# A graph kernel's setup rearranged: two row fetches under way, the last statistics inside the histogram loop

## The chip, the cores and the metric

The kernel runs on one core of one Trainium2 chip. The metric is the device time of one execution in microseconds (us); the median of three runs of the kernel before is 1979.74 us (1979.61 to 1981.22).

## What is computed

3125 nodes with 768 values each pass through two layers. Layer 0 is a residual of two graph convolutions, layer 1 a residual of a graph attention with 12 heads, each behind a normalization of the rows. The 50,000 edges arrive sorted by destination.

```python
edge_index = jnp.stack([src, dst])
h = jnp.maximum(_layernorm(x, axis=-1), 0.0)
x = x + _L0_gnn_ref(h, edge_index, W1, b1, W2, b2)      # two gcn_conv, relu between
h = jnp.maximum(_layernorm(x, axis=-1), 0.0)
x = x + _L1_gnn_ref(h, W_fc, attn_l, attn_r, W_res, src, dst)
# gcn_conv: deg = number of edges into a node + 1; out[dst] += (x @ W.T)[src] * rsqrt(deg[src] * deg[dst])
```

So before the first convolution the kernel needs each node's in-degree, the mean and variance of each row of x, and, for every tile of 128 destination nodes, a table of the source rows that its edges read. That is what the setup makes, and the change touches nothing else.

## The kernel before

The nodes lie in 25 tiles of 128 rows (`nodes`, all resident in SBUF); the last tile has 53 rows. Each engine has its own program, and semaphores order them. The setup is one block (lines 241 to 579), the first convolution starts behind a barrier of all engines at its end.

**Loads.** SyncE issues on one queue, in this order: the destinations for the histogram (L246, L247), the two edge arrays for packing (L248, L249: 125 partitions of 400 values each), x in five groups of five tiles (L253, semaphores `s_x[0]` to `s_x[4]`), the last group's tile of 53 rows by itself (L255, also `s_x[4]`, so that this one reaches 32 when both have landed), and then three stores to the DRAM array `packed` (L257 to L259).

**Histogram (in-degrees).** VectorE turns 14 columns of destinations at a time into two one-hot tiles, `lo_hot` and `hi_hot` (L357), in two buffers; TensorE multiplies them with 14 small matmuls per step into `ps_h` (L514). A step's one-hots can be made once the step two before it is done on TensorE (`s_hdone`). There are 28 steps in 14 rounds of two. A closing matmul (L516) and one that turns a small constant table (L519, `ps_c`) follow.

**Statistics of x.** ScalarE takes them for the first 20 tiles (L567, L569). VectorE takes them for the last five (`XG`), two halves each: ten `bn_stats` (L362) behind the whole histogram loop, after a wait for `s_x[4]`, then five `bn_aggr` (L365). It then copies `place` (L370, behind L519), takes `counts` out of PSUM (L375), and gives ScalarE what it needs to normalize and store the 25 tiles (L578, stores L263 to `table1`).

**Units.** From `counts` on, VectorE and TensorE pass small tiles back and forth (L393 to L463) until each group of edges ("quad") knows its first edge; `row_i` (L453) holds the offsets of the rows of `packed`. One of these steps multiplies by `of_batch` (L533), a table of 0 and 1 that GpSimd makes with a memset (L293) and an affine_select (L311) among its other constants at the start.

**Row fetches.** The 25 quads here, 12 to a pair, make three pairs. For each pair GpSimd copies two columns of offsets to `row_slot` (L329), issues two indirect DMAs (L335), TensorE transposes the rows (L547, `u_cols`), and VectorE decodes them (L474 to L502). GpSimd begins a pair when TensorE has turned the pair before (`u_cols`) and VectorE has passed the first stage of the pair two before (`u_done`). `rows` and the PSUM tile have two places each, `row_slot` has one, and one semaphore `u_rows` counts all fetches.

SyncE writes the decoded units out (L271, L272); behind that comes the barrier, and L680 is SyncE's first instruction behind it.

Of the kernel before, what the change touches and what calls it, by code (L numbers as in the profile page):

```python
# [26 lines left out]
HSTEP = 14  # L27
HCOLS = -(-(-(-E // P)) // (2 * HSTEP)) * 2 * HSTEP
HFULL = E // P
HREST = E - HFULL * P  # L30
XG = 5
# [8 lines left out]
US = P // UD  # L40
CPU = 4
UC = CPU + 1
# [6 lines left out]
QB = 6  # L49
# [3 lines left out]
UR = QB * US * UC  # L53
# [16 lines left out]
def gnn_kernel(nc, x, src, dst, w1t, b1, w2t, b2, wfc, wfct, attn_lt, attn_rt, wrest, out):  # L70
    ctx = ExitStack()

    def sb(stack, name, shape, dt=F32):
        return stack.enter_context(nc.sbuf_tensor(name, shape, dt))
# [4 lines left out]
    def sem(stack, name):  # L79
        return stack.enter_context(nc.semaphore(name))  # L80
# [11 lines left out]
    with ctx:  # L92
# [28 lines left out]
        with ExitStack() as st:  # L121
# [63 lines left out]
            share_b = sb(st, "share_b", [P, QCAP, US])  # L185
            row_e = sb(st, "row_e", [UR, NB])
            row_i = sb(st, "row_i", [UR, NB], I32)
            row_slot = sb(st, "row_slot", [UR, 2], I32)
            pairs_i = sb(st, "pairs_i", [1, 2], I32)
            rows = sb(st, "rows", [UR, 2, 2, P + 1])  # L190
            both_i = sb(st, "both_i", [P, 2 * QB, US, UC], I32)
# [36 lines left out]
            u_stored = sem(st, "u_stored")  # L228
            u_step = sem(st, "u_step")
            u_pe = sem(st, "u_pe")  # L230
            u_slot = sem(st, "u_slot")
            u_done = sem(st, "u_done")
            u_dec = sem(st, "u_dec")
            u_rows = sem(st, "u_rows")
            u_cols = sem(st, "u_cols")
            FILL = 4
            POOL = 5
            ZERO = 5
            CONST = 10
            STAGES = 5  # L240
            with nc.Block() as block:
# [34 lines left out]
                def _(eng):  # L276
# [13 lines left out]
                                      pattern=[[1, NT]], channel_multiplier=-1).then_inc(u_zero, 1)  # L290
                    eng.memset(cum[:, :], 1.0).then_inc(u_zero, 1)
                    eng.memset(by_place[:, :, :, :], 0.0).then_inc(u_zero, 1)
                    eng.memset(of_batch[:, :, :], 0.0).then_inc(u_zero, 1)  # L293
                    eng.memset(ones[:, :], 1.0).then_inc(u_const, 1)
                    eng.memset(ones_b[:, :], 1.0).then_inc(u_const, 1)
                    eng.iota(posn[:, :, :], pattern=[[0, US], [P, UC]], base=0, channel_multiplier=1, allow_small_or_imprecise_dtypes=True).then_inc(u_const, 1)
# [11 lines left out]

                    eng.affine_select(out=by_place[:, :, :, :], in_=by_place[:, :, :, :], compare_op=ALU.not_equal, fill=1.0, base=-1,
                                      pattern=[[0, QB], [-1, US], [0, UC]], channel_multiplier=1).then_inc(u_zero, 1)  # L310
                    eng.affine_select(out=of_batch[:, :, :], in_=of_batch[:, :, :], compare_op=ALU.not_equal, fill=1.0, base=0,  # L311
                                      pattern=[[-QB, NB], [-1, QB], [0, US * UC]], channel_multiplier=1).then_inc(u_zero, 1)
                    eng.wait_ge(u_zero, ZERO + 4)
                    eng.affine_select(out=by_place[:, :, :, :], in_=by_place[:, :, :, :], compare_op=ALU.not_equal, fill=1.0, base=-(US + 1) - 10 * CPU,
                                      pattern=[[0, QB], [0, US], [10, UC]], channel_multiplier=1).then_inc(u_zero, 1)
                    eng.wait_ge(u_zero, ZERO + 5)
                    eng.iota(by_place[0:1, :, :, :], pattern=[[0, QB], [0, US], [P, UC]], base=FRONT - 1, channel_multiplier=0, allow_small_or_imprecise_dtypes=True).then_inc(u_zero, 1)
                    eng.wait_ge(u_zero, ZERO + 6)
                    eng.sem_inc(u_const, 2)

                    eng.wait_ge(u_stored, 48)
                    eng.wait_ge(u_step, 4)
                    pairs = eng.value_load(pairs_i[0:1, 0:1], min_val=1, max_val=QCAP // (2 * QB))
                    eng.wait_ge(u_step, 6)
                    with eng.Fori(0, pairs) as i:
                        eng.wait_ge(u_cols, i + 1)
                        eng.sem_inc(passed, 1)
                        eng.wait_ge(u_done, i + 1)
                        eng.tensor_copy(row_slot[:, :], row_i[:, ds(i * 2, 2)]).then_inc(u_slot, 1)  # L329
                        eng.wait_ge(u_slot, i + 1)  # L330
                        eng.sem_inc(passed, 1)

                        def fetch(b):
                            for k in range(2):
                                eng.indirect_dma_start(out=rows[:, b, k, :], out_offset=None, in_=packed.rearrange("(a c) -> a c", a=1),  # L335
                                                       in_offset=bass.IndirectOffsetOnAxis(ap=row_slot[:, k:k + 1], axis=1)).then_inc(u_rows, 16)
                        with eng.If(eng.snap(i % 2) < 1):
                            fetch(0)
                        with eng.Else():
                            fetch(1)  # L340

                @block.vector
                def _(eng):
# [6 lines left out]
                    eng.wait_ge(u_loaded, 32)  # L350
                    eng.scalar_tensor_tensor(out=pack_f[:, :], in0=pack_d[:, :], scalar=float(1 << SHIFT), in1=pack_s[:, :], op0=ALU.mult, op1=ALU.add).then_inc(u_packed, 1)
                    eng.wait_ge(s_pool, POOL)
                    with eng.Fori(0, HCOLS // HSTEP // 2) as i:
                        for par in range(2):
                            eng.wait_ge(s_hdone, i * 2 + par + 1)
                            for hot_, numbers, n, given in ((lo_hot, lo_iota, PH, lo), (hi_hot, hi_iota, 2 * NT, hi)):
                                eng.tensor_tensor(hot_[:, par, :, :], numbers[:, :, :],  # L357
                                                  given[:, ds((i * 2 + par) * HSTEP, HSTEP)].unsqueeze(1).to_broadcast([P, n, HSTEP]), ALU.is_equal).then_inc(s_lo, 1)
                    eng.wait_ge(s_x[NT // XG - 1], 32)
                    for j in range(XG):  # L360
                        for h in range(2):
                            last = eng.bn_stats(stats[:, j, h, :], nodes[:, NA + j, h * D // 2:(h + 1) * D // 2])  # L362
                    link(last)
                    for j in range(XG):
                        last = eng.bn_aggr(mv[:, j, :], stats[:, j, :, :])  # L365
                    link(last)
# [101 lines left out]
                    with eng.Fori(0, pairs) as i:  # L468
# [1 line left out]
                        n0 = i * STAGES + 1  # L470
                        quads = [P, 2 * QB, US]
                        eng.wait_ge(u_dec, n0)
                        eng.wait_ge(u_cols, i + 2)
                        eng.tensor_copy(both_i[:, :, :, :].rearrange("p q s c -> p (q s c)"), ps_cols[:, :].rearrange("p (b c) -> p b c", b=2)[:, ds(eng.snap(i % 2), 1), 0:2 * UR].rearrange("p b c -> p (b c)"))  # L474
                        eng.tensor_copy(row_d[:, :, :], rows[:, ds(eng.snap(i % 2), 1), :, :].rearrange("p a k c -> p (a k) c"))
                        eng.tensor_tensor(out_u[:, :, :, 0:CPU], posn[:, :, 0:CPU].unsqueeze(1).to_broadcast([P, 2 * QB, US, CPU]),
# [26 lines left out]

                @block.tensor
                def _(eng):
                    eng.sem_inc(u_cols, 1)
                    eng.wait_ge(s_fill, FILL)
                    eng.sem_inc(s_hdone, 1)
                    eng.matmul(ps_h[:, 0:2 * NT], zeros_b[:, :], zeros_b[:, 0:2 * NT], start=True, stop=True).then_inc(s_hdone, 1)
# [18 lines left out]

                    eng.wait_ge(u_step, 3)
                    eng.matmul(ps_h[0:QCAP, 64:64 + 4 * US + 1], owner[:, :], of_tile[:, :], start=True, stop=True).then_inc(u_pe, 1)  # L530
                    eng.wait_ge(u_step, 5)
                    for b in range(NB):
                        last = eng.matmul(ps_r[0:UR, b * 4 * US:(b + 1) * 4 * US], of_batch[:, b, :], parts[:, :, :].rearrange("p v s -> p (v s)"), start=True, stop=True, skip_group_check=True)  # L533
# [6 lines left out]

                    pairs = eng.value_load(pairs_i[0:1, 0:1], min_val=1, max_val=QCAP // (2 * QB))
                    with eng.Fori(0, pairs) as i:
                        eng.wait_ge(u_rows, i * 32 + 32)
                        eng.sem_inc(passed, 1)
                        def turn(b):
                            for k in range(2):
                                last = eng.transpose(ps_cols[:, b * 512 + k * UR:b * 512 + (k + 1) * UR], rows[:, b, k, 1:P + 1], ident[0:UR, 0:UR])  # L547
                            last.then_inc(u_cols, 1)
                        with eng.If(eng.snap(i % 2) < 1):
                            turn(0)  # L550
                        with eng.Else():
                            turn(1)

                @block.scalar
                def _(eng):
                    eng.sem_inc(u_done, 2)
                    eng.wait_ge(s_pool, POOL)
                    for g in range(NA // XG):
                        eng.wait_ge(s_x[g], 16)
                        for k in range(2 * XG):  # L560
                            j = g * XG + k % XG
                            n = 2 * g * XG + k

                            if n > 1:
                                eng.wait_ge(s_stat, n - 1)
                            if k < XG:
                                eng.activation(junk[:, n % 2, :], nodes[:, j, :], ACT.Copy, scale=-1.0 / D, accum_out=neg_mean[:, j:j + 1]).then_inc(s_stat, 1)  # L567
                            else:
                                eng.activation(junk[:, n % 2, :], nodes[:, j, :], ACT.Square, bias=neg_mean[:, j:j + 1], accum_out=squares[:, j:j + 1]).then_inc(s_stat, 1)  # L569
                    eng.wait_ge(s_stat, 2 * NA)  # L570
                    eng.activation(std[:, 0:NA], squares[:, :], ACT.Sqrt, bias=eps[:, 0:1], scale=1.0 / D).then_inc(s_sqrt, 1)
                    eng.wait_ge(s_var, 1)
                    eng.activation(std[:, NA:NT], std[:, NA:NT], ACT.Sqrt).then_inc(s_sqrt, 1)
                    eng.wait_ge(s_var, 2)
                    eng.activation(dinv[:, :], dinv[:, :], ACT.Sqrt).then_inc(s_sqrt, 1)
                    eng.wait_ge(s_scale, 1)
                    with eng.Fori(0, NT) as j:
                        eng.activation(nodes[:, ds(j, 1), :], nodes[:, ds(j, 1), :], ACT.Relu, bias=bi[:, ds(j, 1)],  # L578
                                       scale=sc[:, ds(j, 1)]).then_inc(s_row, 1)
# [1060 lines left out]
```

## Time and profile before

| | |
|---|---|
| median of three runs | 1979.74 us |
| profiled execution, its own time | 1983.46 us |
| its span (first to last instruction) | 1981.7 us |
| busy: TensorE / VectorE / ScalarE / GpSimd | 1358.8 / 1120.8 / 736.4 / 1228.5 us |
| DMA over the span | 585.41 MB, 295 GB/s |
| setup block (first instruction to SyncE's first one behind the barrier) | 110.31 us |
| mean granted TensorE clock | 0.865 of full speed |

The profile is that of one execution, 3.72 us longer than the median of the runs. Times of day in it count from the first instruction. In the timeline rows below, the first number is an instruction's start, the second its duration (for merged rows, from the first start to the last end), and the bracket says how long the engine sat idle before it and what ended that. The rows of stretches give the length, the busy time of each engine with its number of instructions, the granted clock, the share of the sixteen DMA engines that was busy, and the rate.

### The profile page before, as it was taken

Reading aid. Unit: us, or ns where it says so; the run is one execution under the profiler, and the core shown is the slowest. Engines: PE = TensorE matmul, PEld = TensorE weight load, DVE = VectorE, ACT = ScalarE, POOL = GpSimd, SP = SyncE. Lnnn points to the kernel's source line nnn. Section 1 sums busy time; section 2 is a strip of 40 time slices with the busy share of each in tenths; the row PEclk is TensorE's granted clock in tenths of the full one; section 3 lists DMA queues with packets and bytes.
Section 4 is the critical chain, followed back from the end, with each engine's and each line's share of the span. In section 5 each row is a group of like instructions: output and inputs, shape, how many; then the busy total and the mean of one; then the engine's idle time right before and its main releaser. Section 6 shows DMA issues by size and latency. Waiting matters only on the chain. (4 is left out here: it accounts for less than half of the span.)

```text
span 1981.7 us, 43730 instructions
## 1 busy us (share of the span) xinstructions
PE 1358.8 (69%) x13579; PEld 888.8 (45%) x13580; DVE 1120.8 (57%) x2035; ACT 736.4 (37%) x2248; POOL 1228.5 (62%) x1297
## 2 busy tenths in 40 slices
PE   6427777778877667886878778663666666666664
PEld 6314444444544334444445444552444444444443
DVE  6624444544544345555455555443787788778882
ACT  6501111111111100100010010553788888888886
POOL 3147777777777277777777773007667677666640
PEclk9978998998899979889898998896787788787776
DMA  5589999999999499999999994459899999999961
GB/s 210 208 219 355 332 336 330 330 335 330 332 334 331 139 333 325 334 325 322 324 327 337 329 326 159 183 233 325 294 322 338 322 336 337 325 321 321 327 235 38
DMA packets 139351, 585.41 MB, mean 295 GB/s; under 512 B 29847, under 2 KB 31983, under 8 KB 139305
## 3 DMA queue, kind: packets, MB, share of 16 engines
q0 software_dynamic: 100272, 497.49, 71.6%
q1 hardware_dynamic: 31923, 67.91, 9.6%
q10 hardware_dynamic: 7110, 19.43, 2.7%
q8 instruction: 24, 0.39, 0.1%
q14 instruction: 22, 0.18, 0.0%
HBM read 534.62 MB, written 50.12 MB: 295 GB/s over the span
## 5 line engine op out<-in xcount | busy, mean ns | idle before, releaser
L651 POOL DMA_INDIRECT ring_c<-table,slot_c x834 | 797.9, 957 | 310.8 <-issue 288.6
L1212 POOL DMA_INDIRECT ring<-table,slot x417 | 406.1, 974 | 178.8 <-issue 111.2
L687 ACT ACTIVATE slot_c<-units 128x8 int32 (+1 forms) x104 | 21.7, 210 | 858.0 <-DMA ring_c<-table,slot_c 811.0
L1349 ACT ACTIVATE ring<-ring,weight x1200 | 293.0, 335 | 0.6
L1454 PE MATMUL ps_acc<-ring,hot_f 128*32 128x195 f32 x3136 | 191.6, 397 | 118.0 <-DVE ring L1590 104.4
L799 DVE TENSOR_TENSOR hots<-iota,units 128x256 f32<-128x256 bf16 x102 | 43.4, 427 | 379.9 <-PE ps_sum0a L752 125.2
L1590 DVE TENSOR_TENSOR ring<-ring,ps_w 128x3120 f32 x73 | 248.0, 3398 | 16.9 <-ACT ps_w L1337 16.9
L781 PE MATMUL ps_yb<-weights,sum_tb 128*128 128x512 f32 (+1 forms) x600 | 201.9, 493 | 2.4 <-DVE nodes L841 2.4
L781 PE MATMUL ps_ya<-weights,sum_ta 128*128 128x512 f32 (+1 forms) x600 | 199.2, 488 | 2.4 <-DVE nodes L837 2.4
L1454 PEld LDWEIGHTS ps_acc<-ring,hot_f 128*32 128x32 f32 x3136 | 107.2, 128 | 187.1 <-DVE ring L1590 127.1
L781 PEld LDWEIGHTS ps_yb<-weights,sum_tb 128*128 128x128 f32 x600 | 116.3, 194 | 85.1 <-issue 76.9
L781 PEld LDWEIGHTS ps_ya<-weights,sum_ta 128*128 128x128 f32 x600 | 115.2, 192 | 83.6 <-issue 75.3
L752 PE MATMUL ps_sum0a<-ring_c,hots 128*32 128x192 f32 x1600 | 85.3, 363 | 81.8 <-DMA ring_c<-table,slot_c 81.8
L1323 ACT ACTIVATE ps_n<-o_g 32x192 f32<-32x192 f32 x400 | 129.7, 324 | 8.4 <-DVE nodes L1534 4.1
L752 PE MATMUL ps_sum0b<-ring_c,hots 128*32 128x192 f32 x1600 | 85.8, 365 | 65.0 <-DMA ring_c<-table,slot_c 65.0
L752 PE MATMUL ps_sum1b<-ring_c,hots 128*32 128x192 f32 x1536 | 86.9, 379 | 61.7 <-DMA ring_c<-table,slot_c 61.6
L752 PE MATMUL ps_sum1a<-ring_c,hots 128*32 128x192 f32 x1536 | 84.9, 374 | 55.8 <-DMA ring_c<-table,slot_c 55.8
L752 PEld LDWEIGHTS ps_sum0a<-ring_c,hots 128*32 128x32 f32 x1600 | 57.1, 119 | 107.8 <-issue 81.7
L752 PEld LDWEIGHTS ps_sum0b<-ring_c,hots 128*32 128x32 f32 x1600 | 57.7, 120 | 90.2 <-issue 73.2
L752 PEld LDWEIGHTS ps_sum1b<-ring_c,hots 128*32 128x32 f32 x1536 | 56.9, 123 | 88.7 <-issue 74.2
L752 PEld LDWEIGHTS ps_sum1a<-ring_c,hots 128*32 128x32 f32 x1536 | 57.3, 122 | 81.2 <-issue 69.2
L1381 PE MATMUL ps_n<-wres_b,turned_g 128*128 128x128 f32 x300 | 63.4, 391 | 34.2 <-ACT ps_n L1323 19.4
(279 smaller groups left out, 1944.2 us busy)
## 6 DMA issues: line engine op xcount, KB each, us to landing
ring_c<-table,slot_c POOLq DMA_INDIRECT x834, 5.3
table<-ft SPq DMA_DIRECT2D x25, 396.0 KB, 2.6
table<-nodes SPq DMA_DIRECT2D x25, 384.0 KB, 3.3
table<-nodes ACTq DMA_DIRECT2D x25, 384.0 KB
turned_table<-h_t SPq DMA_DIRECT2D x25, 384.0 KB, 2.3
turned_g<-turned_table SPq DMA_DIRECT2D x25, 384.0 KB
nodes<-in_x ACTq DMA_DIRECT2D x24, 384.0 KB
out_x<-nodes SPq DMA_DIRECT2D x24, 384.0 KB
```

The costliest lines, as they stand in the source:

```text
L651: eng.indirect_dma_start(out=ring[:, t * QH + k, :], out_offset=None, in_=table, in_offset=bass.IndirectOffsetOnAxis(ap=slot[t][:, k:k + 1 ...
L687: eng.activation(slot[t][:, :], units[:, ds(q, 1), t * QH:(t + 1) * QH + t].rearrange("p a c -> p (a c)"), ACT.Copy).then_inc(slot_ready[t ...
L752: last = eng.matmul(block_of(par, s, g), hot, rows[:, g * GB:(g + 1) * GB], start=start, stop=True, skip_group_check=True)
L781: last = eng.matmul(ps_y[:, c0:c0 + n], sum_t[:, k, :], w[:, k, c0:c0 + n], start=(k == 0), stop=(k == KB - 1))
L799: eng.tensor_tensor(hots[k][:, :, :].rearrange("p (s c) d -> p s c d", c=CPU), iota0[:, :].unsqueeze(1).unsqueeze(2).to_broadcast([P, 2, C ...
L1212: eng.indirect_dma_start(out=ring[:, b * RB + at * FROW:b * RB + (at + 1) * FROW], out_offset=None, in_=table3, in_offset=bass.IndirectOff ...
L1323: last = eng.activation(ps_n[s * UD:(s + 1) * UD, c0:c0 + GN], o[g * UD:(g + 1) * UD, s, :], ACT.Copy)
L1349: last = eng.activation(head, head, ACT.Copy, scale=weight[:, c, h:h + 1])
L1381: last = eng.matmul(ps_n[:, c0:c0 + P], turned[:, k * P:(k + 1) * P], wres_b[:, :], start=False, stop=True, skip_group_check=True)
L1454: last = eng.matmul(acc_of(s, g), hot_f[:, c, s * UD:(s + 1) * UD], ring[:, x0 + g * GW:x0 + (g + 1) * GW], start=False, stop=True, skip_g ...
L1590: eng.tensor_tensor(mine, mine, given_w[:, 0:CPU, s * H:(s + 1) * H].unsqueeze(3).to_broadcast([P, CPU, H, FH]), ALU.mult).then_inc(scaled ...
```

## The change

Four edits, all in the setup.

1. GpSimd no longer waits for `u_cols` before a pair's fetch. `row_slot` has two places, and each parity of pairs has a semaphore of its own (`u_rows[0]`, `u_rows[1]`). VectorE's `u_done` is the only wait left.
2. `of_batch` is made behind a wait for `s_counts`, that is when the histogram is done, and no longer among the first constants. TensorE waits for it (`u_zero`) before L533.
3. The ten `bn_stats` stand inside the last ten of the 14 histogram rounds, one behind the second step of each. The wait for `s_x[4]` stands before these ten rounds, so behind the first four.
4. Semaphore counts follow (`s_var`, `u_zero`, `u_cols`).

```diff
-            row_slot = sb(st, "row_slot", [UR, 2], I32)
+            row_slot = sb(st, "row_slot", [UR, 2, 2], I32)
...
-            u_rows = sem(st, "u_rows")
+            u_rows = [sem(st, f"u_rows{b}") for b in range(2)]
...
-                    eng.memset(of_batch[:, :, :], 0.0).then_inc(u_zero, 1)
...
+                    eng.sem_inc(u_const, 2)
+                    eng.wait_ge(s_counts, 1)
+                    eng.memset(of_batch[:, :, :], 0.0).then_inc(u_zero, 1)
+                    eng.wait_ge(u_zero, ZERO + 6)
                     eng.affine_select(out=of_batch[:, :, :], in_=of_batch[:, :, :], compare_op=ALU.not_equal, fill=1.0, base=0,
                                       pattern=[[-QB, NB], [-1, QB], [0, US * UC]], channel_multiplier=1).then_inc(u_zero, 1)
...
                     with eng.Fori(0, pairs) as i:
-                        eng.wait_ge(u_cols, i + 1)
-                        eng.sem_inc(passed, 1)
                         eng.wait_ge(u_done, i + 1)
-                        eng.tensor_copy(row_slot[:, :], row_i[:, ds(i * 2, 2)]).then_inc(u_slot, 1)
-                        eng.wait_ge(u_slot, i + 1)
+                        eng.tensor_copy(row_slot[:, ds(eng.snap(i % 2), 1), :].rearrange("p a k -> p (a k)"), row_i[:, ds(i * 2, 2)]).then_inc(u_zero, 1)
+                        eng.wait_ge(u_zero, i + (ZERO + 8))
...
-                                                       in_offset=bass.IndirectOffsetOnAxis(ap=row_slot[:, k:k + 1], axis=1)).then_inc(u_rows, 16)
+                                                       in_offset=bass.IndirectOffsetOnAxis(ap=row_slot[:, b, k:k + 1], axis=1)).then_inc(u_rows[b], 16)
...
+                    steps_of = HCOLS // HSTEP // 2
+                    with eng.Fori(0, steps_of - 2 * XG) as i:
+                        make_hots(i)
                     eng.wait_ge(s_x[NT // XG - 1], 32)
-                    for j in range(XG):
-                        for h in range(2):
-                            last = eng.bn_stats(stats[:, j, h, :], nodes[:, NA + j, h * D // 2:(h + 1) * D // 2])
-                    link(last)
+                    by_half = nodes[:, :, :].rearrange("p t (h d) -> p (t h) d", h=2)
+                    with eng.Fori(0, 2 * XG) as i:
+                        make_hots(i + (steps_of - 2 * XG))
+                        eng.bn_stats(stats[:, :, :, :].rearrange("p t h s -> p (t h) s")[:, ds(i, 1), :].rearrange("p a s -> p (a s)"),
+                                     by_half[:, ds(i + 2 * NA, 1), :].rearrange("p a d -> p (a d)")).then_inc(s_var, 1)
+                    eng.wait_ge(s_var, 2 * XG)
...
+                    eng.wait_ge(u_zero, ZERO + 7)
                     eng.wait_ge(u_step, 5)
...
                     with eng.Fori(0, pairs) as i:
-                        eng.wait_ge(u_rows, i * 32 + 32)
-                        eng.sem_inc(passed, 1)
                         def turn(b):
+                            eng.wait_ge(u_rows[b], i * 16 + 32 - 16 * b)
+                            eng.sem_inc(passed, 1)
```

How the instructions stand, at three places. A row gives the line, the operation with its output and inputs, the shape, and the semaphores that it waits for.

VectorE at the end of the histogram, before:

```order
L357 ISA [waits s_hdone]
L357 TENSOR_TENSOR lo_hot<-lo_iota,lo 128x896
L357 REGISTER_ALU
L357 TENSOR_TENSOR hi_hot<-hi_iota,hi 128x700
L353 REGISTER_ALU
L353 COMPARE_AND_BRANCH
L362 BN_STATS stats<-nodes 128x6 [waits s_x4]
L362 BN_STATS stats<-nodes 128x6 x9
L365 BN_AGGR mv<-stats 128x2 [waits s_dve]
```

The same place now, from the end of the first loop (four rounds) on:

```order
L359 COMPARE_AND_BRANCH
L363 UNCONDITIONAL_BRANCH [waits s_x4]
L363 ISA
L356 ISA [waits s_hdone]
L356 TENSOR_TENSOR lo_hot<-lo_iota,lo 128x896
L356 REGISTER_ALU
L356 TENSOR_TENSOR hi_hot<-hi_iota,hi 128x700
...
L365 BN_STATS stats<-nodes 128x6
L363 REGISTER_ALU
L363 COMPARE_AND_BRANCH
L369 BN_AGGR mv<-stats 128x2 [waits s_var]
```

The wait for `s_x4` stood behind all 28 steps and now stands before the ninth; a round's second pair of one-hots is left out of the rows.

GpSimd around `of_batch`, before:

```order
L292 MEMSET by_place 8x120
L293 MEMSET of_batch 120x2400
L294 MEMSET ones 128x128
...
L309 AFFINE_SELECT by_place<-by_place 8x120
L311 AFFINE_SELECT of_batch<-of_batch 120x2400
L314 AFFINE_SELECT by_place<-by_place 8x120 [waits u_zero]
```

GpSimd now:

```order
L307 AFFINE_SELECT by_place<-by_place 8x120
L310 AFFINE_SELECT by_place<-by_place 8x120 [waits u_zero]
L313 IOTA by_place 1x120 [waits u_zero]
L317 MEMSET of_batch 120x2400 [waits u_zero,s_counts]
L319 AFFINE_SELECT of_batch<-of_batch 120x2400 [waits u_zero]
L324 TENSOR_LOAD pairs_i [waits u_step,u_stored]
```

Both instructions on `of_batch` moved behind every other constant and behind the histogram.

GpSimd's fetch loop, before:

```order
L329 ISA [waits u_cols,u_done]
L329 COPY row_slot<-row_i 120x2
L337 REGISTER_ALU [waits u_slot]
L337 COMPARE_AND_BRANCH
L335 DMA rows<-packed,row_slot 120x129 x2
```

GpSimd's fetch loop now:

```order
L328 ISA [waits u_done]
L328 REGISTER_ALU
L328 COPY row_slot<-row_i 120x2
L329 REGISTER_ALU
L336 COMPARE_AND_BRANCH [waits u_zero]
L334 DMA rows<-packed,row_slot 120x129 x2
```

The wait for TensorE's transposes (`u_cols`) is gone; that for VectorE's first stage (`u_done`) is left.

## Rows read from the trace of the kernel before

**Rows 1.** The timeline, SyncE: its first instruction behind the setup's barrier.

```profile
110.31 0.34 SPq L680 DMA_DIRECT2D weights<-in_w1t  x1
```

**Rows 2.** The timeline, TensorE: the histogram's matmuls and the one behind them.

```profile
12.39 1.88 PE L514 MATMUL ps_h<-hi_hot,lo_hot 128*64 128x50 bf16 x14 [9.45 <-DVE hi_hot L357]
16.97 44.78 PE L514 MATMUL ps_h<-hi_hot,lo_hot 128*64 128x50 bf16 x378 [2.71 <-DVE hi_hot L357]
...
61.84 0.57 PE L519 MATMUL ps_c<-ident,by_place 8*120 8x8 f32 x2
```

**Rows 3.** The timeline, VectorE: two casts, two makings of one-hots.

```profile
7.50 0.41 DVE L348 CAST lo<-lo_i 128x392 bf16<-128x392 int32 x1
7.95 2.80 DVE L349 CAST hi<-hi_i 128x392 bf16<-128x392 int32 x1
...
12.25 4.05 DVE L357 TENSOR_TENSOR lo_hot<-lo_iota,lo 128x896 bf16<-128x896 bf16 x1
...
20.65 0.63 DVE L357 TENSOR_TENSOR lo_hot<-lo_iota,lo 128x896 bf16<-128x896 bf16 x1 [0.59 <-PE ps_h L514]
```

**Rows 4.** The timeline, GpSimd: the two instructions on `of_batch`.

```profile
8.10 2.09 POOL L293 MEMSET of_batch<- 120x2400 bf16 x1
...
12.72 3.13 POOL L311 TENSOR_SCALAR_AFFINE_SELECT of_batch<-of_batch 120x2400 bf16<-120x2400 bf16 x1
```

**Rows 5.** Stretches: length, busy time by engine, granted clock, DMA share, GB/s.

```profile
10.00:30.75 20.75, 15.65 (x131) 15.50 (x132) 15.48 (x23) 15.43 (x34) 7.12 (x15) 1.00 1.03 402
31.50:34.75 3.25, 3.25 (x30) 3.25 (x30) 2.07 (x5) 3.25 (x7) 0.00 (x0) 1.00 0.32 122
35.00:39.25 4.25, 4.25 (x38) 4.25 (x38) 2.58 (x5) 4.25 (x12) 0.00 (x0) 1.00 0.06 25
39.25:41.25 2.00, 2.00 (x19) 2.00 (x19) 1.41 (x4) 2.00 (x5) 0.00 (x0) 1.00 0.06 23
```

**Rows 6.** DMA issues of SyncE from 17 to 30 us: line, count, KB each.

```profile
packed<-pack_f SPq DMA_DIRECT2D x1, 195.3 KB
nodes<-in_x SPq DMA_DIRECT2D x1, 159.0 KB
```

**Rows 7.** The timeline, SyncE: when the load of the last tile of x was issued.

```profile
18.11 0.37 SPq L255 DMA_DIRECT2D nodes<-in_x  x1
```

**Rows 8.** The timeline, VectorE: from the last statistics to the row offsets.

```profile
59.57 4.69 DVE L362 BATCH_NORM_STATS2 stats<-nodes 128x6 f32<-128x384 f32 x10
...
64.91 0.16 DVE L370 COPY place<-ps_c 120x8 f32<-120x8 f32 x1
...
65.29 0.37 DVE L375 COPY counts<-ps_h 64x25 f32<-64x25 f32 x2
...
67.85 0.15 DVE L396 TENSOR_SCALAR over_m<-of_tile 25x4 f32<-25x4 f32 x1
...
78.53 0.24 DVE L453 TENSOR_SCALAR row_i<-row_e,place 120x20 int32<-120x20 f32 x1
```

**Rows 9.** The timeline, GpSimd and TensorE: fetches of the first two pairs.

```profile
82.24 0.99 POOL L335 DMA_INDIRECT rows<-packed,row_slot  x1 [0.31 <-issue]
88.21 0.19 POOL L329 COPY row_slot<-row_i 120x2 int32 x1 [4.98 <-PE ps_cols L547]
...
90.81 1.22 POOL L335 DMA_INDIRECT rows<-packed,row_slot  x1 [0.30 <-issue]
...
96.12 0.66 PE L547 MATMUL ps_cols<-ident,rows 120*128 120x120 f32 x2 [8.19 <-DMA rows<-packed,row_slot]
```

**Rows 10.** The timeline, VectorE: first and last instruction of decoding, pairs one to three.

```profile
88.16 0.41 DVE L474 CAST both_i<-ps_cols 128x240 int32 x1 [4.70 <-PE ps_cols L547]
...
93.15 0.18 DVE L502 TENSOR_TENSOR units<-src_h 128x12 f32 x1
96.99 0.41 DVE L474 CAST both_i<-ps_cols 128x240 int32 x1 [3.67 <-PE ps_cols L547]
...
108.42 0.18 DVE L502 TENSOR_TENSOR units<-src_h 128x12 f32 x1
```

More of the change, by code:

```diff
@@ L230, in gnn_kernel @@
             u_pe = sem(st, "u_pe")
-            u_slot = sem(st, "u_slot")
             u_done = sem(st, "u_done")
             u_dec = sem(st, "u_dec")
-            u_rows = sem(st, "u_rows")
+            u_rows = [sem(st, f"u_rows{b}") for b in range(2)]
             u_cols = sem(st, "u_cols")
@@ L237, in gnn_kernel @@
             POOL = 5
-            ZERO = 5
+            ZERO = 4
             CONST = 10
@@ L310, in _ @@
                                       pattern=[[0, QB], [-1, US], [0, UC]], channel_multiplier=1).then_inc(u_zero, 1)
+                    eng.wait_ge(u_zero, ZERO + 3)
+                    eng.affine_select(out=by_place[:, :, :, :], in_=by_place[:, :, :, :], compare_op=ALU.not_equal, fill=1.0, base=-(US + 1) - 10 * CPU,
+                                      pattern=[[0, QB], [0, US], [10, UC]], channel_multiplier=1).then_inc(u_zero, 1)
+                    eng.wait_ge(u_zero, ZERO + 4)
+                    eng.iota(by_place[0:1, :, :, :], pattern=[[0, QB], [0, US], [P, UC]], base=FRONT - 1, channel_multiplier=0, allow_small_or_imprecise_dtypes=True).then_inc(u_zero, 1)
+                    eng.wait_ge(u_zero, ZERO + 5)
+                    eng.sem_inc(u_const, 2)
+                    eng.wait_ge(s_counts, 1)
+                    eng.memset(of_batch[:, :, :], 0.0).then_inc(u_zero, 1)
+                    eng.wait_ge(u_zero, ZERO + 6)
                     eng.affine_select(out=of_batch[:, :, :], in_=of_batch[:, :, :], compare_op=ALU.not_equal, fill=1.0, base=0,
                                       pattern=[[-QB, NB], [-1, QB], [0, US * UC]], channel_multiplier=1).then_inc(u_zero, 1)
[L313 to L319, printed above, removed]
                     eng.wait_ge(u_stored, 48)
@@ L352, in _, with make_hots @@
                     eng.wait_ge(s_pool, POOL)
-                    with eng.Fori(0, HCOLS // HSTEP // 2) as i:
+                    def make_hots(i):
                         for par in range(2):
@@ L472, in _ @@
                         eng.wait_ge(u_dec, n0)
-                        eng.wait_ge(u_cols, i + 2)
+                        eng.wait_ge(u_cols, i + 1)
                         eng.tensor_copy(both_i[:, :, :, :].rearrange("p q s c -> p (q s c)"), ps_cols[:, :].rearrange("p (b c) -> p b c", b=2)[:, ds(eng.snap(i % 2), 1), 0:2 * UR].rearrange("p b c -> p (b c)"))
@@ L505, in _ @@
                 def _(eng):
-                    eng.sem_inc(u_cols, 1)
                     eng.wait_ge(s_fill, FILL)
@@ L571, in _ @@
                     eng.activation(std[:, 0:NA], squares[:, :], ACT.Sqrt, bias=eps[:, 0:1], scale=1.0 / D).then_inc(s_sqrt, 1)
-                    eng.wait_ge(s_var, 1)
+                    eng.wait_ge(s_var, 2 * XG + 1)
                     eng.activation(std[:, NA:NT], std[:, NA:NT], ACT.Sqrt).then_inc(s_sqrt, 1)
-                    eng.wait_ge(s_var, 2)
+                    eng.wait_ge(s_var, 2 * XG + 2)
                     eng.activation(dinv[:, :], dinv[:, :], ACT.Sqrt).then_inc(s_sqrt, 1)
```

## The prediction

> **What bounds the kernel now.** I read the timeline of the setup engine by engine first, since the change touches nothing behind the setup's barrier, which SyncE passes at 110.31 us [rows 1]. What the setup gains or loses by then moves the whole of the rest, which I take as unchanged. Then I followed the setup's own chain. Up to 61.75 us it is the histogram on TensorE: one step of 14 matmuls, a stall, and then 27 steps without a gap in 44.78 us, 1.66 us each [rows 2]. VectorE is not the limit there: in each step it sits idle for 0.59 us until TensorE frees a buffer [rows 3]. From 61.75 us the chain is VectorE's: ten bn_stats, until 64.26 us, the copy of `place`, and `counts` at 65.29 us [rows 8]. From there 13.24 us of small steps lead to `row_i` at 78.53 us [rows 8], and three fetches with their decoding end at 108.60 us [rows 10]. Last I read the rate of DMA by stretches, since the change puts a wait for x into the histogram [rows 5].
>
> **The wait for x (edit 3).** VectorE now waits for all of the last group of x behind 8 steps. Before, nobody showed when that group lands, since the wait stood at 59.57 us and cost nothing. So it has to be read from the DMA rows. Until 30.75 us the engines move 402 GB/s at full share; from 31.50 to 34.75 us 0.32 of them are busy at 122 GB/s, about five engines of 25 GB/s; from 35.00 to 39.25 us the share is 0.06, one engine of sixteen, at 25 GB/s; then 23 GB/s until 41.25 us [rows 5]. What does one engine carry for so long? Late on the queue are the 159.0 KB of the last tile of x, 53 rows, issued at 18.11 us, and behind it the store of 195.3 KB [rows 6, 7]. If the tile runs on one engine, its 163 thousand bytes at 25 GB/s take 6.5 us. If the store runs on five, a fifth of it, 40 thousand bytes, fits the last 2.00 us at 23 GB/s (46 thousand), on the same engine. Then the tile occupies 32.8 to 39.25 us, and the group has landed at about 39.6 us (some tenths for the last write and the signal, an estimate). The other reading is that the store holds that engine and x is in when the five engines stop, at about 35 us; 200 thousand bytes at 25 GB/s would take 8 us, so the store had to begin there at 33 us. I take 39.6, because the tile was issued first and the step from 25 to 23 GB/s fits the change of transfer.
>
> The Trainium skill ("DMA: Bandwidth & Descriptors", section "Why a DMA increments its semaphore by 16 and not by 1") says that a DMA issued from SyncE is split over the largest number of engines up to 16 that divides its slowest dimension: one for 53 rows, five for 125. By that rule the reading with 39.6 is the right one and the sum stays at +8.4; by the other reading it would be +3.7. The 0.32 and the 0.06 of the trace agree with it.
>
> What it costs: TensorE finishes eight steps and stands still. VectorE resumes at 39.6; one step's one-hots take 1.65 - 0.59 = 1.06 us, where 1.65 is the distance of two steps [rows 3]. TensorE resumes at 40.7. Twenty steps are left, 20 x 1.66 = 33.2 us, so it ends at 73.9 us instead of 61.75: **+12.2 us**. A pause itself costs TensorE little: after 9.45 idle us the first step took 1.88 us, 0.2 more, and the granted clock is 1.00 in every stretch shown [rows 2, 5].
>
> **The statistics inside the loop (edit 3).** Ten bn_stats take 4.69 us, 0.47 each [rows 8]; one stands in each round, which has two idle times of 0.59 us [rows 3]. I cost them at nothing; if nothing hid them it would be up to 4.7 us. What they no longer do is stand behind the histogram. Before, `counts` came 65.29 - 61.75 = 3.54 us behind the last step. Now VectorE waits for L519, which ends 62.41 - 61.75 = 0.66 us behind it, plus a tenth for the signal, plus 0.38 us from `place` to `counts` [rows 2, 8]: 1.14 us. **-2.4 us**.
>
> **`of_batch` later (edit 2).** At the start it held VectorE: beside the memset of 2.09 us a cast took 2.80 us, where its like took 0.41; beside the affine_select of 3.13 us a making of one-hots took 4.05 us, where others take 0.63 [rows 3, 4]. Freeing that brings steps forward (step 1 would follow step 0 at once and not after 2.71 idle us [rows 2]), but all of it now lies in front of the wait for x and is worth nothing. In the new place the two run beside the small steps behind `counts`: the memset from about 0.6 to 2.7 us after `counts` begins, the affine_select from there to 5.9. If `over_m`, 2.56 us behind `counts` [rows 8], is the first instruction held, it goes on at 5.9: **+3.4 us** on the way to `row_i`, which equals the 3.42 us by which the one-hots were held. Ends: 0, if small instructions slip through, as no row shows them beside such a neighbour; 5.2 us, both instructions whole. TensorE needs `of_batch` at L533, behind the steps that are held, so it is ready by then.
>
> **Two fetches under way (edit 1).** Decoding a pair takes 93.33 - 88.16 = 5.17 us; the second starts at 96.99 because TensorE waited 8.19 us for its rows [rows 9, 10]. Now GpSimd goes on behind the first pair's second DMA, at 83.23 us. From copy to second issue takes 90.81 - 88.21 = 2.60 us, and from there to the rows 96.12 - 90.81 = 5.31 us [rows 9]: rows at about 91.3 us, turned by 92, before VectorE is free at 93.3. The third pair is released by the first of the five stages of the first decoding, about a quarter of 5.17 us in: 89.4 us, an estimate. Its rows come 2.60 + 5.31 us later, at 97.4, turned at 98.1, and VectorE is free at 98.5. So three decodings stand end to end, 88.16 + 15.5 = 103.7 us instead of 108.60: **-4.8 us**, with a tenth lost between them. Ends: 0 and -4.9. One `row_slot` copy more in flight costs nothing; the removed wait has no one behind it on GpSimd but the next fetch. TensorE's waits keep their place.
>
> **Sum.** +12.2 - 2.4 + 3.4 - 4.8 = **+8.4 us**. The stores of the tiles (25 of them) move with the histogram too, but end before the last decoding, as before. The profiled execution took 1983.46 us, so its like would take 1991.9; it lies 3.7 us above the median of the runs, against which the result is read: 1979.7 + 8.4 = **1988.1 us**.
>
> **Rivals.**
> 1. Faster: x is in when the ninth step asks. All other steps then count: step 1 starts at 14.05 and not 16.97 us (-2.9), -2.4, +3.4, -4.8, together -6.7, 1973.0 us. The point from which it decides: every microsecond that the group lands earlier takes one off, so landing before 39.6 - 8.4 = 31.2 us makes the kernel faster. For it speaks that most bytes of x have moved at 30.75 us; against it the five and the one engine still at work behind that [rows 5]. Chance 0.11.
> 2. x in at 34.9 us (the store holds the one engine): +3.7, 1983.4 us. For it the size of the store; against it the order of issue [rows 6, 7]. Chance 0.07.
> 3. `of_batch` holds nobody: +5.0, 1984.7 us. For it the tiny instructions of that chain, which may need little; against it the 4.05 and the 2.80 [rows 3]. Chance 0.16.
> 4. The fetches do not overlap (the change does not do what it says): all terms but the -4.8 stay, +13.2, 1992.9 us. For it, that GpSimd issues them one behind the other; against it the 4.98 us that it sat idle for `u_cols` [rows 9]. Chance 0.05.
>
> **How the numbers follow.** The forecast, with `of_batch` holding VectorE by 3.4 to 5.2 us (+8.4 to +10.2), has 0.61. The range goes from 1983.0 to 1992.0: it takes in rival 2, rival 3, both ends of `of_batch`, and leaves out rivals 1 and 4. A measurement of this kernel can tell about 0.2%, 4.0 us, from no change. Faster by more: rival 1, 0.11. Within: rival 2 and a small part of rival 3, 0.09. Slower by more: the rest, 0.80.
>
> **What would show it.** In the profile of the changed kernel: TensorE's row of matmuls broken behind the eighth step with an idle time of about 15 us, and VectorE's ninth making of one-hots at 39 to 40 us, released by a DMA of x; from there no gap to about 74 us; `counts` within 1.5 us of the last step; GpSimd's memset and affine_select beside VectorE's small steps, one of which lasts some 3 us; three decodings 5.2 us apart; SyncE behind the barrier at about 118.7 us. No gap in TensorE's row, or one that ends before 31 us, makes the forecast wrong in sign; a gap that ends at 35 us is rival 2.

## The result and the profile after

The changed kernel took 1992.49 us in the median of ten runs (1988.71 to 1996.54), the kernel before 1980.2 us beside it (1978.29 to 1986.47). The ratio is 1.0058, 95% interval 1.0045 to 1.0071: slower by 11.5 us (8.9 to 14.1). The profiled execution of after took 1990.11 us, with a span of 1988.2 us.

First, where the difference lies. SyncE's row behind the setup's barrier, which stood at 110.31 us [rows 1], in the timeline of after:

```profile
120.73 1.79 SPq L684 DMA_DIRECT2D weights<-in_w1t  x4
```

The setup is 10.42 us longer, which lies within the interval. Behind the barrier the two profiled executions differ by 3.9 us the other way (1867.5 against 1871.4 us), which is less than the 8 us by which single runs of the kernel before differ from each other.

TensorE in after, timeline: the matmuls of the histogram, and the transposes of the fetched rows.

```profile
12.29 13.43 PE L517 MATMUL ps_h<-hi_hot,lo_hot 128*64 128x50 bf16 x112 [9.34 <-DVE hi_hot L356]
41.39 33.23 PE L517 MATMUL ps_h<-hi_hot,lo_hot 128*64 128x50 bf16 x280 [15.68 <-DVE hi_hot L356]
...
101.69 0.63 PE L551 MATMUL ps_cols<-ident,rows 120*128 120x120 f32 x2 [5.25 <-DMA rows<-packed,row_slot]
105.15 0.63 PE L551 MATMUL ps_cols<-ident,rows 120*128 120x120 f32 x2 [2.83 <-DMA rows<-packed,row_slot]
111.60 0.63 PE L551 MATMUL ps_cols<-ident,rows 120*128 120x120 f32 x2 [5.81 <-DMA rows<-packed,row_slot]
```

The row that was unbroken from 16.97 to 61.75 us [rows 2] is broken behind 112 matmuls, eight steps, and TensorE stands still for 15.68 us. Then it does the other 20 steps in 33.23 us, 1.66 each as ever. VectorE's timeline says what it waited for, and where the later terms went:

```profile
40.28 0.62 DVE L356 TENSOR_TENSOR lo_hot<-lo_iota,lo 128x896 bf16<-128x896 bf16 x1 [16.66 <-DMA nodes<-in_x]
...
46.04 0.55 DVE L365 BATCH_NORM_STATS2 stats<-nodes  x1
46.72 0.62 DVE L356 TENSOR_TENSOR lo_hot<-lo_iota,lo 128x896 bf16<-128x896 bf16 x1
...
75.69 0.37 DVE L379 COPY counts<-ps_h 64x25 f32<-64x25 f32 x2
76.21 2.10 DVE L382 TENSOR_SCALAR dinv<-counts 128x25 f32<-128x25 f32 x1
76.30 2.01 DVE L384 RECIPROCAL std<-std 128x25 f32<-128x25 f32 x1
78.67 0.32 DVE L386 RECIPROCAL dinv<-dinv 128x25 f32<-128x25 f32 x1 [0.36 <-ACT dinv L579]
79.02 2.55 DVE L387 TENSOR_TENSOR sc<-std,dinv 128x25 f32<-128x25 f32 x1
...
82.53 0.15 DVE L400 TENSOR_SCALAR over_m<-of_tile 25x4 f32<-25x4 f32 x1
...
93.32 0.24 DVE L457 TENSOR_SCALAR row_i<-row_e,place 120x20 int32<-120x20 f32 x1
...
102.56 0.41 DVE L478 CAST both_i<-ps_cols 128x240 int32 x1 [4.30 <-PE ps_cols L551]
...
108.23 0.41 DVE L478 CAST both_i<-ps_cols 128x240 int32 x1 [0.51 <-DVE units L506]
...
113.86 0.41 DVE L478 CAST both_i<-ps_cols 128x240 int32 x1 [0.48 <-DVE units L506]
...
118.83 0.18 DVE L506 TENSOR_TENSOR units<-src_h 128x12 f32 x1
```

The ninth pair of one-hots waits for the load of x until 40.28 us. A `bn_stats` of 0.55 us then fills one of the two idle times of each round. `counts` comes 1.07 us behind the last step, and behind it `dinv` lasts 2.10 us and `sc` 2.55, where each took 0.18 before. (The reciprocal of `std`, begun right behind `dinv`, took 2.01 us and ended with it; before, it took 0.31.) GpSimd's timeline shows what runs beside these two, and when the fetches begin:

```profile
76.18 2.10 POOL L317 MEMSET of_batch<- 120x2400 bf16 x1 [64.48 <-DVEq L381]
78.43 3.13 POOL L319 TENSOR_SCALAR_AFFINE_SELECT of_batch<-of_batch 120x2400 bf16<-120x2400 bf16 x1 [0.15 <-POOL of_batch L317]
...
97.95 0.19 POOL L328 COPY row_slot<-row_i  x1
...
104.08 0.20 POOL L328 COPY row_slot<-row_i  x1 [2.63 <-DVEq L486]
```

`dinv` ends within 0.03 us of the memset, `sc` within 0.02 us of the affine_select. The second fetch now starts 4.6 us ahead of the first decoding, not together with it [rows 9, 10]. Last, the stretches of after that answer to [rows 5] (same columns):

```profile
31.50:34.75 3.25, 0.00 (x0) 0.00 (x0) 0.00 (x0) 3.25 (x7) 0.00 (x0) 1.00 0.32 124
35.00:39.25 4.25, 0.00 (x0) 0.00 (x0) 0.00 (x0) 4.25 (x11) 0.00 (x0) 1.00 0.06 26
39.25:41.25 2.00, 0.00 (x0) 0.00 (x0) 0.97 (x2) 2.00 (x5) 0.00 (x0) 1.00 0.06 23
```

DMA did what it did before; only now VectorE waits for it, and TensorE for VectorE: both are at 0.00 in the first two stretches.

The setup's 10.42 us by terms, read from these rows and from those of before:

| stretch of the setup | before | after | change | forecast |
|---|---|---|---|---|
| up to the last step of the histogram | 61.75 | 74.62 | +12.87 | +12.2 |
| from there to `counts` | 3.54 | 1.07 | -2.47 | -2.4 |
| `counts` to `row_i` | 13.24 | 17.63 | +4.39 | +3.4 |
| `row_i` to the first decoding | 9.63 | 9.24 | -0.39 | with the next |
| three decodings, first start to last end | 20.44 | 16.45 | -3.99 | -4.8 |
| last decoding to the barrier | 1.71 | 1.72 | 0.01 | 0 |

### The profile page after: what moved, and what is told of

The parts are those of the page before. It is cut to its first block and busy times, and to the rows that moved or that the text cites. A ratio compares the mean times of both kernels' runs of the same rounds, so it can differ in the third digit from the quotient of the medians.

```text
span 1988.2 us, 43751 instructions
## 1 busy us (share of the span) xinstructions
PE 1345.5 (68%) x13579; PEld 884.6 (44%) x13580; DVE 1120.5 (56%) x2035; ACT 736.3 (37%) x2248; POOL 1226.4 (62%) x1297
## 5 line engine op out<-in xcount | busy, mean ns | idle before, releaser
L1458 PE MATMUL ps_acc<-ring,hot_f 128*32 128x195 f32 x3136 | 186.6, 389 | 115.6 <-DVE ring L1594 100.8
L756 PE MATMUL ps_sum1b<-ring_c,hots 128*32 128x192 f32 x1536 | 82.8, 366 | 59.8 <-DMA ring_c<-table,slot_c 59.8
L756 PE MATMUL ps_sum1a<-ring_c,hots 128*32 128x192 f32 x1536 | 80.3, 358 | 60.0 <-DMA ring_c<-table,slot_c 60.0
```

Source lines behind the costliest of these rows:

```text
L756: last = eng.matmul(block_of(par, s, g), hot, rows[:, g * GB:(g + 1) * GB], start=start, stop=True, skip_group_check=True)
L1458: last = eng.matmul(acc_of(s, g), hot_f[:, c, s * UD:(s + 1) * UD], ring[:, x0 + g * GW:x0 + (g + 1) * GW], start=False, stop=True, skip_g ...
```

## The experiments

Eight kernels, each timed in five rounds beside the kernel before on the same chip. The table puts the change of the setup (from the one profile of each, against 110.31 us) beside the change of the time (interval of the ratio times the median of before, 1980.77 us for the first four and 1982.54 us for the rest).

| kernel | setup ends, us | change of the setup | median, us | ratio, 95% interval | change of the time, us |
|---|---|---|---|---|---|
| e1: last tile's load in two | 115.97 | +5.7 | 1989.74 | 1.0040, 1.0026 to 1.0053 | +5.1 to +10.5 |
| e2: wait five rounds later | 104.99 | -5.3 | 1975.68 | 0.9975, 0.9964 to 0.9986 | -7.1 to -2.8 |
| e3: `of_batch` early | 117.09 | +6.8 | 1986.64 | 1.0037, 1.0021 to 1.0054 | +4.2 to +10.7 |
| e4: edit 1 alone | 106.01 | -4.3 | 1976.88 | 0.9983, 0.9969 to 0.9997 | -6.1 to -0.6 |
| e5: edit 3 undone | 107.35 | -3.0 | 1978.70 | 0.9979, 0.9970 to 0.9989 | -5.9 to -2.2 |
| e6: e2, `of_batch` early | 103.47 | -6.8 | 1974.58 | 0.9961, 0.9946 to 0.9976 | -10.7 to -4.8 |
| e7: e2, `of_batch` in pieces | 100.50 | -9.8 | 1971.19 | 0.9945, 0.9930 to 0.9960 | -13.9 to -7.9 |
| e8: e2, memset early | 102.82 | -7.5 | 1975.65 | 0.9961, 0.9945 to 0.9976 | -10.9 to -4.8 |

In each the setup's change lies within the interval of the time's, which fits the reading that what the setup gains or loses moves the rest whole. The setups come from one profile each, and in these the histogram's first step starts anywhere from 12.03 us (e7) to 12.62 us (e2), so half a microsecond between two setups says nothing by itself.

**e1, is it the tile of 53 rows?** After, with the load of that tile split into 48 and 5 rows.

```diff
-                            eng.dma_start(nodes[0:r1 - r0 - full * P, g * XG + full, :], x[r0 + full * P:r1, :]).then_inc(s_x[g], 16)
+                            for a0, a1 in ((0, 48), (48, LAST)):
+                                eng.dma_start(nodes[a0:a1, g * XG + full, :], x[r0 + full * P + a0:r0 + full * P + a1, :]).then_inc(s_x[g], 16)
...
-                    eng.wait_ge(s_x[NT // XG - 1], 32)
+                    eng.wait_ge(s_x[NT // XG - 1], 48)
```

> The changed kernel, with the load of the last tile of x (53 rows) cut into one of 48 and one of 5 rows. My theory: the 53 rows run on one DMA engine and land last, so VectorE's wait for x (until 40.28 us in the changed kernel) ends at about 34 to 35 us, when the five late engines are done; the histogram ends some 5.5 to 6 us earlier, SyncE passes the barrier at about 115 us and not 120.7, and the time is about 6 us below the changed kernel's: +5 to +6 us against the kernel before. Rival (the store of 195.3 KB holds that engine, or the whole queue is late): the wait still ends at 40 us and the time is the changed kernel's, +11 to +12 us.

VectorE's timeline in e1, the ninth pair of one-hots:

```profile
35.65 0.63 DVE L357 TENSOR_TENSOR lo_hot<-lo_iota,lo 128x896 bf16<-128x896 bf16 x1 [11.84 <-DMA nodes<-in_x]
```

The wait ends 4.63 us earlier than in after, and the setup 4.76 us earlier, where 5.5 to 6 were expected. And the late stretch of DMA, at a share of 0.06 in before and after, is empty (same columns as [rows 5]):

```profile
39.25:41.25 2.00, 2.00 (x19) 2.00 (x19) 1.41 (x4) 2.00 (x6) 0.00 (x0) 1.00 0.00 0
```

The same bytes in another split land earlier, so it is this tile that ran on the one engine, and not the store behind it. (SyncE issued the store earlier in e1 too, at 24.05 and not 29.26 us, so the empty stretch alone could be read as the store's. The wait can't: it is for x, and with the store on that engine x would have been in at about 35 us in after, not at 40.28.)

**e2, is it the place of the wait?** After, with the wait for x behind nine rounds and a `bn_stats` behind each step of the last five.

```diff
-                    with eng.Fori(0, steps_of - 2 * XG) as i:
+                    with eng.Fori(0, steps_of - XG) as i:
                         make_hots(i)
...
-                    with eng.Fori(0, 2 * XG) as i:
+                    with eng.Fori(0, XG) as i:
+                        def half(par):
...
+                        make_hots(i + (steps_of - XG), half)
```

> The changed kernel, with the wait for x behind nine rounds instead of four, and the ten bn_stats in the last five rounds, one behind each step. My theory (the loss is where the wait stands, not the statistics in the loop): no gap in TensorE's row, its 28 steps end at about 58.6 us (12.3 + 28 x 1.65), 16 us earlier than in the changed kernel; SyncE passes the barrier at about 104.7 us: 5 to 6 us faster than before, ratio 0.997. Rival (bn_stats in the loop delay TensorE by what they take): 4.7 us later, about the time of before.

TensorE's timeline in e2, the whole histogram in one row:

```profile
12.62 46.42 PE L520 MATMUL ps_h<-hi_hot,lo_hot 128*64 128x50 bf16 x392 [9.68 <-DVE hi_hot L356]
```

No gap, at 1.66 us a step, with the statistics inside; they cost nothing there. The sign of the change turns over with nothing moved but the wait and these ten instructions. `row_i` still comes 17.84 us behind `counts`: the loss to `of_batch` is as in after.

**e3, what does `of_batch` cost where it now stands?** After, with its memset and affine_select back among the first constants.

```diff
+                    eng.memset(of_batch[:, :, :], 0.0).then_inc(u_zero, 1)
                     eng.memset(ones[:, :], 1.0).then_inc(u_const, 1)
...
-                    eng.wait_ge(s_counts, 1)
-                    eng.memset(of_batch[:, :, :], 0.0).then_inc(u_zero, 1)
```

> The changed kernel, with of_batch's memset and affine_select back among the first constants. My theory: they hold VectorE at the start again, but that lies in front of the wait for x and changes nothing there; dinv and sc behind counts are held no longer, so row_i comes 13.2 us and not 17.6 us behind counts: barrier at about 116.3 us, 4.4 us below the changed kernel, +7 us against before. Rival (of_batch's place costs nothing, the steps behind counts are slow for another reason): row_i still 17.6 us behind counts, time as the changed kernel.

`counts` to `row_i` takes 13.34 us (before 13.24, after 17.63): the whole 4.3 us comes back. The one-hots of 4.05 us and the 2.71 us of stall behind the first step come back too, but ahead of the wait for x, where they cost nothing. That wait ends at 40.80 us here, half a microsecond later than in after, so the setup is 3.64 us shorter and not 4.3.

**e4, edit 1 by itself.** The kernel before with edit 1 and nothing else.

```diff
-                        eng.wait_ge(u_cols, i + 1)
-                        eng.sem_inc(passed, 1)
                         eng.wait_ge(u_done, i + 1)
...
-                        eng.wait_ge(u_rows, i * 32 + 32)
+                            eng.wait_ge(u_rows[b], i * 16 + 32 - 16 * b)
```

> The kernel before with edit 1 alone (two fetches under way). My theory: the three decodings stand end to end with about 0.5 us between two of them, 16.4 us instead of 20.4 from the first to the end of the last; barrier at about 106 us, 4 to 4.4 us faster than before, ratio 0.998. Rival (the fetches slow each other down, or the stores of the tiles delay them): less than 2 us.

VectorE's timeline in e4, the first instruction of each decoding and the last of the third:

```profile
87.86 0.41 DVE L471 CAST both_i<-ps_cols 128x240 int32 x1 [4.32 <-PE ps_cols L544]
...
93.51 0.41 DVE L471 CAST both_i<-ps_cols 128x240 int32 x1 [0.50 <-DVE units L499]
...
99.13 0.41 DVE L471 CAST both_i<-ps_cols 128x240 int32 x1 [0.48 <-DVE units L499]
...
104.11 0.18 DVE L499 TENSOR_TENSOR units<-src_h 128x12 f32 x1
```

Three decodings in 16.43 us, and the first one 0.30 us earlier: 4.3 us, as in after. The gap of half a microsecond between decodings is there too.

**e5, edits 1 and 2 without edit 3.** After, with the statistics and the wait for x behind the whole loop, as in the kernel before.

```diff
-                    with eng.Fori(0, 2 * XG) as i:
-                        make_hots(i + (steps_of - 2 * XG))
-                        eng.bn_stats(stats[:, :, :, :].rearrange("p t h s -> p (t h) s")[:, ds(i, 1), :].rearrange("p a s -> p (a s)"),
...
+                    for j in range(XG):
+                        for h in range(2):
+                            last = eng.bn_stats(stats[:, j, h, :], nodes[:, NA + j, h * D // 2:(h + 1) * D // 2])
```

> The changed kernel with edit 3 undone: the ten bn_stats behind the whole histogram again, edits 1 and 2 kept. My theory: no gap in TensorE's row, which ends at about 58.6 us; counts 3.5 us behind it and not 1.1; row_i 17.6 us behind counts as in the changed kernel; barrier at about 107.2 us, 3 us faster than before, ratio 0.998. Rival (edit 2 alone already costs what the kernel lost): slower than before.

The histogram runs without a gap to 58.73 us, `counts` is 3.54 us behind it, and `row_i` 17.58 us behind `counts`. The kernel is faster than before: edits 1 and 2 together gain 3.0 us, and the slowdown is edit 3's, which adds 120.73 - 107.35 = 13.4 us to them.

**e6, which place of `of_batch` is the cheaper one, if nothing covers either?** e2 with e3's edit.

```diff
+                    eng.affine_select(out=of_batch[:, :, :], in_=of_batch[:, :, :], compare_op=ALU.not_equal, fill=1.0, base=0,
...
-                    eng.wait_ge(s_counts, 1)
-                    eng.memset(of_batch[:, :, :], 0.0).then_inc(u_zero, 1)
```

> The wait for x behind nine rounds (as in the run with the late statistics), and of_batch back among the first constants. My theory: the histogram's second step waits again, as before (2.7 us idle), and row_i is 13.3 us behind counts: end of TensorE's row at 61.7 us, counts at 62.9, barrier at about 103.6 us, 6.7 us faster than before, ratio 0.997; so edit 2 by itself loses about 1.4 us against leaving of_batch where it was. Rival: of_batch early costs nothing at the start, barrier at about 100.5 us.

The first step's stall is back (TensorE goes on at 16.99 us), and `row_i` is 13.57 us behind `counts`. The setup is 1.52 us shorter than e2's: behind `counts` the two instructions cost 17.84 - 13.57 = 4.27 us, at the start 2.73 (`counts` at 62.84 and not 60.11). The timed intervals of e2 and e6 overlap, so this rests on the rows. The 13.57 us are 0.33 more than the 13.24 of before, though nothing is held here:

```profile
65.42 0.15 DVE L399 TENSOR_TENSOR of_tile<-upto 25x4 f32<-25x4 f32 x1 [0.30 <-DVE upto L398]
```

This idle time of 0.30 to 0.31 us stands behind `upto` in e2, e6, e7 and e8, the four kernels with e2's loop, and in none of the others. It has nothing to do with `of_batch`; where it comes from was not tested.

**e7, a place where it holds nobody.** e2 with the memset early in the histogram, and the affine_select in ten pieces, each released by a step's second one-hot, so that it falls into VectorE's idle time.

```diff
-                    eng.wait_ge(s_counts, 1)
                     eng.memset(of_batch[:, :, :], 0.0).then_inc(u_zero, 1)
                     eng.wait_ge(u_zero, ZERO + 6)
...
+                    for p in range(NB // 2):
+                        eng.wait_ge(s_lo, 2 * (6 + p) + 2)
+                        eng.affine_select(out=of_batch[:, 2 * p:2 * p + 2, :], in_=of_batch[:, 2 * p:2 * p + 2, :], compare_op=ALU.not_equal, fill=1.0, base=-2 * QB * p,
```

> The wait for x behind nine rounds, and of_batch made during the histogram: the memset at about 12 us beside the first one-hots, the affine_select in ten pieces of two batches, each released by VectorE's one-hots of one step, so that it falls into VectorE's idle time of 0.59 us. My theory: the memset reads nothing and holds no one-hots, a piece takes 0.3 to 0.4 us and delays them little; row_i 13.3 us behind counts, TensorE's row ends at 58.6 to 60 us, barrier at 100.5 to 102 us, 9 us faster than before, ratio 0.9955. Rival (the memset or the pieces hold the one-hots): TensorE's row ends 3 us or more later, no gain over the other kernels.

GpSimd's timeline in e7, the memset and the first and last piece:

```profile
12.08 2.10 POOL L316 MEMSET of_batch<- 120x2400 bf16 x1 [0.15 <-POOL by_place L313]
21.93 0.48 POOL L320 TENSOR_SCALAR_AFFINE_SELECT of_batch<-of_batch 120x240 bf16<-120x240 bf16 x1 [7.75 <-DVE hi_hot L357]
...
36.70 0.46 POOL L320 TENSOR_SCALAR_AFFINE_SELECT of_batch<-of_batch 120x240 bf16<-120x240 bf16 x1 [1.19 <-DVE hi_hot L357]
```

VectorE's timeline in e7, beside the memset:

```profile
11.89 0.61 DVE L357 TENSOR_TENSOR lo_hot<-lo_iota,lo 128x896 bf16<-128x896 bf16 x1
12.43 0.51 DVE L357 TENSOR_TENSOR hi_hot<-hi_iota,hi 128x700 bf16<-128x700 bf16 x1
```

TensorE has no gap (46.43 us from 12.03), and `row_i` comes 13.56 us behind `counts`. This has the shortest setup and the lowest ratio of all, 0.9945 of the kernel before; its timed interval just overlaps those of e6 and e8, so the order of the three rests on the setups.

**e8, which of the two holds which instruction?** e2 with the memset early and only the affine_select behind `counts`.

```diff
+                    eng.memset(of_batch[:, :, :], 0.0).then_inc(u_zero, 1)
                     eng.memset(ones[:, :], 1.0).then_inc(u_const, 1)
...
                     eng.wait_ge(s_counts, 1)
-                    eng.memset(of_batch[:, :, :], 0.0).then_inc(u_zero, 1)
-                    eng.wait_ge(u_zero, ZERO + 6)
```

> The wait for x behind nine rounds, the memset of of_batch among the first constants, the affine_select alone behind s_counts. It tells which of the two holds which instruction. My theory: beside the affine_select dinv or, if that passes, sc is held until it ends, once and by 2 to 3 us; row_i 15.5 to 16.4 us behind counts; the early memset holds the cast of hi (2.8 us) but the load of the edges for packing ends no earlier, so the start moves by 0.3 us at most; barrier at about 103.5 us. Rival (the hold comes from the memset and the pause between the two): row_i 13.3 us behind counts.

VectorE's timeline in e8:

```profile
60.59 0.18 DVE L384 TENSOR_SCALAR dinv<-counts 128x25 f32<-128x25 f32 x1
...
61.14 0.32 DVE L388 RECIPROCAL dinv<-dinv 128x25 f32<-128x25 f32 x1
61.49 2.31 DVE L389 TENSOR_TENSOR sc<-std,dinv 128x25 f32<-128x25 f32 x1
```

The affine_select runs from 60.65 to 63.78 us. `dinv`, begun 0.06 us ahead of it, takes its 0.18; the reciprocal passes beside it in its usual 0.32; `sc` is held until it ends. `row_i` is 15.67 us behind `counts`, 2.10 more than the 13.57 of e6, which has the same loop and holds nobody there: that is the affine_select's part. It is 2.17 us less than e2's 17.84, and so is the setup: that is the memset's. The early memset does hold the cast of `hi` again (2.81 us), but `counts` comes at 60.08 us, as in e2 (60.11). So of the two it is the affine_select that costs e6 its 2.73 us at the start.

## Why the prediction was right, and where it was not

The forecast was +8.4 us, slower with a chance of 0.80. It was slower, by the mechanism named. But the sum was 2.0 us low for the setup (10.4), and the median of 1992.49 us lies half a microsecond above the range. (The ratio of the runs taken side by side, 1.0058, put on the 1979.74 us against which the forecast was to be read, gives 1991.2 us, inside it.)

**The wait for x** (+12.2, was +12.87). It was right that the wait costs what the last group lands late, and that the one engine still at work from 35 us on carries the tile of 53 rows. e1 shows it, and rival 2 falls. By the rule that the Trainium skill states ("DMA: Bandwidth & Descriptors", section "Why a DMA increments its semaphore by 16 and not by 1"), the load of 48 rows is split over sixteen engines and that of 53 rows runs on one; e1 agrees with its 4.63 us. The size was off by 0.7: the wait ended at 40.28 and not at 39.6, as the prediction put the end of the transfer at the step from 25 to 23 GB/s, with some tenths for the signal. What of this is the last write and what the signal, no row tells. The pause itself cost TensorE nothing more: 20 steps in 33.23 us, at a granted clock of 1.00 (full speed).

**Rival 1**, x in already, is what e2 builds, with the wait put where x is in: -5.3 us in the setup, where the rival was worked out at -6.7. Of the 1.4 between them, 0.9 is `of_batch` (17.84 - 13.57 = 4.27 where 3.4 stood) and 0.3 the idle time behind `upto` that e6 shows.

**The statistics in the loop** (-2.4, was -2.47): as worked out. The rows of after and e2 show the `bn_stats` within idle times.

**`of_batch` later** (+3.4, was +4.39). This is the step that failed in its working. The instruction held first was to be `over_m`, 2.56 us behind `counts`; `over_m` took its 0.15 us. Held were `dinv`, beside the memset (2.10 - 0.18 = 1.92 us), and `sc`, beside the affine_select (2.55 - 0.18 = 2.37 us), together 4.29. Both stand between `counts` and `over_m`, and the prediction had read past them. So 4.29 of the 5.23 us of both GpSimd instructions count, midway between the forecast's 3.4 and its upper end of 5.2. Rival 3, nobody held, falls; e3, e6 and e7 show the cost going away when both instructions are moved, and e8 half of it when one is. `sc` and the one-hots, which read two tiles, were held beside the affine_select, which reads and writes `of_batch`; the one-hots were not held beside the memset in e7, which only writes. `dinv`, which reads one tile, was held by the memset. The Trainium skill ("SBUF — State Buffer", section "Who interferes with whom") has the rule: VectorE and GpSimd share a pair of ports, a VectorE instruction with two inputs in SBUF is blocked by a GpSimd instruction that reads SBUF and not by one that only writes it, and copy, cast and tensor_scalar in their two-port modes by either. The rows agree, with 2.55 and 2.10 us held and 0.51 and 0.61 not; that `dinv` runs in such a mode no row shows by itself.

**Two fetches under way** (-4.8, was -4.38 with the earlier start of the first decoding). The three decodings do stand end to end, and rival 4 falls. But the distance of two is 5.67 and 5.63 us, and not 5.2: between them VectorE loses 0.51 and 0.48 us, where a tenth was allowed. TensorE had turned the rows by 105.78 and 112.23 us, before VectorE began on them at 108.23 and 113.86, so it isn't that; the row names VectorE's own last instruction. Before, this time lay under the wait for the rows. What of it is branching, register work or a semaphore, no run tells apart. (By its own terms the rows of the second and third pair were due at 91.1 and 97.3 us, not 91.3 and 97.4; nothing hangs on it.)

So three terms were mis-sized (by 0.7, 1.0 and 0.4 us), all to the slow side, and none was found that the prediction had left out.

## What to carry to other kernels

A wait that costs nothing at the end of a loop can cost all of a transfer's lateness when it is moved forward: look for the end of the transfer in the rate of DMA first, and put the wait behind that, or split the transfer that is late. Where GpSimd work is moved beside small VectorE steps, go through these steps one by one from the first, by what each reads. Work cut in pieces that fit into VectorE's idle times was free here, where the two places of the whole cost 2.7 and 4.3 us.

## What was not expected

- A `tensor_scalar` on 128x25 values was held for the whole of a memset that reads nothing (2.10 us for 0.18), while in e7 the one-hots of 128x700 and 128x896 passed beside this memset at 0.51 and 0.61 us. A reciprocal passed beside the affine_select (0.32 us, after and e8); the one beside the memset took 2.01 us, but it stood right behind `dinv`, and no row tells which of the two held it.
- A turn of VectorE's decoding loop costs 0.5 us when nothing hides it.
